# Routing ahead of the experts: where tokens are scaled, when low halves are taken, and when expert 1's weights are asked for

### Which function is being tuned?

```
h = layernorm(x) * (1 + ca) + sa
x = x + ga * attention(h, Wqkv, Wout)          # band of 128 keys, softmax
h = layernorm(x) * (1 + cb) + sb               # the routed rows
probs = softmax(h @ gate_w.T + gate_b); top_k(probs, 2)
for c in range(2):                             # first and second choice
    slot = idx * 640 + position among the tokens of this expert; dropped if position >= 640
    xbuf[slot] = h                             # scattered rows
    hmid = relu(xbuf[e] @ W1[e] + b1[e]); yb = hmid @ W2[e] + b2[e]
    y += yb[slot] * prob
x = x + gb * y
```

### Which lines change?

In the routing rounds of the chunks, the two whole-chunk operations of GpSimd (`route_scale`, `route_shift`) and VectorE's four-tile `norm_rows` into `h2` are gone; VectorE now makes the same rows in two passes of `scalar_tensor_tensor`, a tile each: `part_scale` (subtract the mean, times the scale row; step 5) and `part_modulate` (times the reciprocal deviation, plus the shift row; step 6). For the early half of the last chunk `part_scale` moves from step 14 to 15 and `part_modulate` from step 15 to 16. In the steps 15 and later of the last chunk `attn_low_part` stands ahead of `normalise` instead of behind it. The late half's turn (`route_part_transposes(NC + 1)`) is made in the middle of the second tile of expert 0's first down product. Two of the four high and low splits of expert 1's weights are made half an expert earlier; one `finish` moves into the hidden loop. On the synchronous queue the weights of expert 1 are asked for right behind the first part of expert 0's rows, and `b2B` once the second part has landed.

```diff
--- before.py
+++ after.py
@@ -277,16 +277,16 @@
 
                 return c if c == LAST and name in LATE_NAMES else c - 1
 
-            ROUTE_AT = {"stats": 4, "rstd": 5, "norm": 6, "scale": 6, "shift": 7, "token": 8, "pack": 9, "low": 9,
+            ROUTE_AT = {"stats": 4, "rstd": 5, "scale": 5, "shift": 6, "token": 8, "pack": 9, "low": 9,
                         "turn": 11, "logits": 12, "softmax": 13, "exp": 13, "top": 13, "counts": 15, "slots": 16, "send": 16}
-            LAST_AT = {"stats": 4, "rstd": 5, "norm": 5, "scale": 6, "shift": 7, "token": 7, "pack": 8, "low": 8,
+            LAST_AT = {"stats": 4, "rstd": 5, "scale": 5, "shift": 6, "token": 7, "pack": 8, "low": 8,
                        "turn": 9, "logits": 10, "softmax": 10, "exp": 11, "top": 11, "counts": 12, "slots": 12, "send": 13}
 
             def route_at(c):
                 return LAST_AT if c == LAST else ROUTE_AT
 
             OUT_AT = 12
-            EARLY_AT = {"add": 13, "stats": 14, "rstd": 15, "modulate": 15, "pack": 16, "low": 16, "turn": 17, "logits": 18}
+            EARLY_AT = {"add": 13, "stats": 14, "scale": 15, "rstd": 15, "modulate": 16, "pack": 16, "low": 16, "turn": 17, "logits": 18}
             LATE_OUT = {16: (0, 1), 17: (2, 3), 18: (4,)}
             SEND_AT = {13: (0, 1, 2), 14: (3, 4, 5), 15: (6,), 16: (7,)}
 
@@ -337,8 +337,8 @@
              probT_ready, cur_ready, prev_ready, pv_done, attn_hi, attn_lo, k_halo, v_halo) = (sem(n) for n in (
                  "scores_done", "merged", "maxed", "exp_done", "rinv_ready", "norm_ready", "pt_done", "probT_ready", "cur_ready", "prev_ready", "pv_done", "attn_hi", "attn_lo",
                  "k_halo", "v_halo"))
-            x2_ready, r_stat, r_mv, r_var, r_rstd, r_xn, r_scaled, r_h2, r_pack_hi, r_pack = (
-                sem(n) for n in ("x2_ready", "r_stat", "r_mv", "r_var", "r_rstd", "r_xn", "r_scaled",
+            x2_ready, r_stat, r_mv, r_var, r_rstd, r_xn, r_h2, r_pack_hi, r_pack = (
+                sem(n) for n in ("x2_ready", "r_stat", "r_mv", "r_var", "r_rstd", "r_xn",
                                  "r_h2", "r_pack_hi", "r_pack"))
             r_soft, r_exp, r_count, r_lift, r_send, sent = (
                 sem(n) for n in ("r_soft", "r_exp", "r_count", "r_lift", "r_send", "sent"))
@@ -364,15 +364,6 @@
 
                 if r < NC:
                     eng.wait_ge(prev_ready, H * r + 2)
-
-            def route_scale(eng, r):
-
-                eng.wait_ge(r_xn, r)
-                eng.tensor_tensor(h2[:], h2[:], modrow[:, batch(r - 1), 2:3, :].to_broadcast([P, TILES, D]), ALU.mult).then_inc(r_scaled, 1)
-
-            def route_shift(eng, r):
-                eng.wait_ge(r_scaled, r)
-                eng.tensor_tensor(h2[:], h2[:], modrow[:, batch(r - 1), 1:2, :].to_broadcast([P, TILES, D]), ALU.add).then_inc(r_h2, 1)
 
             def route_low(eng, r):
                 c, t0, nt, rows_out = route_round(r)
@@ -785,8 +776,7 @@
                             if ft == 3:
                                 pe.wait_ge(late_free, 1)
                             up_product(pe, 0, 0, 0, ft)
-                        down_product(pe, 0, 0, 0)
-                        route_part_transposes(NC + 1)
+                        down_product(pe, 0, 0, 0, lambda: route_part_transposes(NC + 1))
                         route_logits(NC + 1)
                         pe.wait_ge(rows_turned, 2)
                         for ft in range(FT):
@@ -975,9 +965,11 @@
                             if k_ == FT - 1:
                                 route_pack(NC + 1)
                                 route_part_h2T(NC + 1)
+                                split_high(act, 1, 1, 0)
                                 route_exp(NC + 1)
+                                split_high(act, 1, 1, 1)
                             if k_ == 2 * FT - 1:
-                                for i in range(4):
+                                for i in range(2, 4):
                                     split_high(act, 1, 1, i)
 
                     act.wait_ge(c_loaded, 16 * B)
@@ -1070,7 +1062,7 @@
 
                         new, old = i < H or not last, i >= 1 and (i <= H or not last)
                         for stage, unit, there in ((merge, i, new), (invert_sum, i - 1, old), (row_max, i, new),
-                                                   (normalise, i - 1, old)):
+                                                   (attn_low_part, i - 4, last and i > H - 2), (normalise, i - 1, old)):
                             if there:
                                 stage(c, unit)
 
@@ -1206,8 +1198,11 @@
 
                     def part_stats(r):
                         c, t0, nt, rows_out = route_round(r)
-                        dve.wait_ge(x2_ready, 2 * c + r - NC + 1)
+                        dve.wait_ge(x2_ready, 2 * r if r < NC else 2 * c + r - NC + 1)
                         norm_stats(dve, c * TILES, stats[1], meanvar[1], r_stat, r_mv, r, range(t0, t0 + nt))
+
+                    def part_scale(r):
+                        c, t0, nt, rows_out = route_round(r)
                         dve.wait_ge(r_mv, r)
                         for s in range(t0, t0 + nt):
                             op = dve.scalar_tensor_tensor(h2[:, s, :], x[:, c * TILES + s, :], meanvar[1][:, s, 0:1],
@@ -1236,10 +1231,10 @@
                                 keep_k(c, (i - LAG) // 2)
                             if i == 12 and not last:
                                 keep_v(c, 0)
-                            softmax_step(c, i, last)
                             if last and i == EARLY_AT["logits"]:
                                 route_softmax(NC)
-                            if last:
+                            softmax_step(c, i, last)
+                            if last and i <= H - 2:
                                 attn_low_part(c, i - 4)
                             if last and i == EARLY_AT["logits"]:
                                 route_top(NC)
@@ -1248,10 +1243,11 @@
                             if last and i == at["slots"]:
                                 route_slots(c)
                             if not first and i == at["stats"]:
-                                dve.wait_ge(x2_ready, 2 * c)
-                                norm_stats(dve, (c - 1) * TILES, stats[1], meanvar[1], r_stat, r_mv, c)
-                            if not first and i == at["norm"]:
-                                norm_rows(dve, (c - 1) * TILES, h2, meanvar[1], rstd[1], r_rstd, r_xn, c)
+                                part_stats(c)
+                            if not first and i == at["scale"]:
+                                part_scale(c)
+                            if not first and i == at["shift"]:
+                                part_modulate(c)
                             if not first and i == at["token"]:
                                 route_tokens(c)
                             if not first and i == at["top"]:
@@ -1260,6 +1256,8 @@
                                 add_attention(c, 0)
                             if last and i == EARLY_AT["stats"]:
                                 part_stats(NC)
+                            if last and i == EARLY_AT["scale"]:
+                                part_scale(NC)
                             if last and i == EARLY_AT["modulate"]:
                                 part_modulate(NC)
                                 route_tokens(NC)
@@ -1290,6 +1288,7 @@
                         hidden_low(dve, 0, 0)
                         hidden_low(dve, 0, 1)
                         part_stats(NC + 1)
+                        part_scale(NC + 1)
                         for k_ in range(2, FT):
                             hidden_low(dve, 0, k_)
                             if k_ == 5:
@@ -1302,19 +1301,22 @@
                         route_top(NC + 1)
                         lift_base(NC + 1)
                         route_slots(NC + 1)
+                        for i in range(2):
+                            split_low(dve, 1, 1, i)
                         for k_ in range(FT, 2 * FT):
                             hidden_low(dve, 0, k_)
                         dve.wait_ge(b2_loaded, 16)
                         first_batches(dve, 0)
                         finish(dve, 0, 0, 0)
                         turn_first_part(dve, 2)
-                        for i in range(4):
+                        for i in range(2, 4):
                             split_low(dve, 1, 1, i)
                         first_batches(dve, 1)
-                        for g in range(1, 3):
-                            finish(dve, 0, 0, g)
+                        finish(dve, 0, 0, 1)
                         for k_ in range(2 * FT, UG):
                             hidden_low(dve, 0, k_)
+                            if k_ == 2 * FT + 3:
+                                finish(dve, 0, 0, 2)
                         turn_part(dve, 1, 1, 0)
                         first_batches(dve, 2)
                         finish(dve, 0, 0, 3)
```

(17 more changed lines are left out.)

### What does the profiler show before the change?

How to read it: one execution, slowest core, us unless ns; L and a number is a source line. 1 busy time by engine, 2 the same in 40 slices (tenths; PEclk the granted TensorE clock), 3 DMA queues, 4 the chain that set the end, 5 groups by cost and what they waited for, 6 DMA issues and landing times.

```text
span 1152.1 us, 25519 instructions
## 1 busy us (share of the span) xinstructions
PE 1096.0 (95%) x9548; PEld 719.4 (62%) x9548; DVE 810.3 (70%) x1739; ACT 679.0 (59%) x1892; POOL 512.0 (44%) x555
## 2 busy tenths in 40 slices
PE   6999999999999999999998898899999999999996
PEld 3455655655655655655655566565867768585865
DVE  6776586586586596586577687697777868686855
ACT  5677476476476476477476564537374654637361
POOL 2243264364364364265255465344344442524342
PEclk9999999999999999999999999999999999999999
DMA  9743000100000000000200001674355373634000
GB/s 332 142 158 127 20 1 20 38 2 25 34 1 24 33 2 29 28 1 25 77 24 33 20 18 48 174 148 73 98 99 140 65 155 82 150 104 87 22 21 9
DMA packets 109715, 77.46 MB, mean 67 GB/s; under 512 B 72842, under 2 KB 100634, under 8 KB 109340
## 3 DMA queue, kind: packets, MB, share of 16 engines
q1 hardware_dynamic: 98844, 54.32, 19.4%
q0 software_dynamic: 10752, 21.54, 6.4%
HBM read 49.99 MB, written 33.78 MB: 73 GB/s over the span
## 4 chain that ended last, share of the span: by engine, by line
PE 78%; issue 6%; POOL 5%; ACT 5%; DVE 4%; DMA 1%; SPq 0%; ACTq 0%; POOLq 0%; DVEq 0%
PE up L1611 17%; PE down L1635 17%; PE gen L565 11%; PE gen L579 6%; PE gen L656 6%; PE score L602 5%; PE pt L613 5%; PE pv L633 5%; PE pv L640 3%; ACT prob L874 2%; POOL probT_split L1382 1%; POOL h L371 1%; POOL probT_split L1384 1%; ACT probT L882 1%; ACT h L842 1%
## 5 line engine op out<-in xcount | busy, mean ns | idle before, releaser
L1661 ACT ACTIVATE hid<-up,b1T 128x512 f16<-128x512 f32 (+1 forms) x192 | 120.8, 629 | 179.0 <-PE up L1611 172.2
L1635 PE MATMUL down<-w,hid 128*128 128x256 f16 x1920 | 214.5, 273 | 5.4 <-issue 3.1
L1382 POOL TENSOR_SCALAR_AFFINE_SELECT probT_split<-probT 128x512 f32<-128x512 f32 x128 | 101.1, 790 | 261.9 <-ACT probT L882 257.8
L1611 PE MATMUL up<-xT,w 128*128 128x512 f16 (+1 forms) x1152 | 212.3, 345 | 3.8 <-issue 2.4
L1635 PEld LDWEIGHTS down<-w,hid 128*128 128x128 f16 x1920 | 186.8, 98 | 32.2 <-issue 4.7
L565 PE MATMUL gen<-hT,big 128*128 128x512 f16 x768 | 185.1, 380 | 7.4 <-ACT h2T L908 4.3
L874 ACT ACTIVATE prob<-score,negmax 128x128 f32<-128x128 f32 x512 | 180.7, 373 | 0.9 <-DVE negmax L1058 0.7
L1611 PEld LDWEIGHTS up<-xT,w 128*128 128x128 f16 x1152 | 113.0, 98 | 98.1 <-issue 4.8
L1757 POOL DMA_INDIRECT out<-y,tail x80 | 85.6, 1070 | 190.4 <-DVE y L1707 176.8
L1677 DVE TENSOR_TENSOR hid<-hid 128x512 f16<-128x512 f32 (+1 forms) x192 | 112.7, 604 | 62.9 <-ACT hid L1662 43.6
L882 ACT ACTIVATE probT<-pt 128x512 f32<-128x512 f32 x128 | 76.8, 600 | 97.1 <-PE pt L613 96.1
(11 more groups left out here) (166 smaller groups left out, 1551.4 us busy)
## 6 DMA issues: line engine op xcount, KB each, us to landing
slot_inputs<-empty_row SPq DMA_DIRECT2D x80, 129.5 KB, 2.5
raw<-slot_inputs SPq DMA_DIRECT2D x28, 320.0 KB
big<-in_L_ffn_W SPq DMA_DIRECT2D x28, 256.0 KB
big<-in_L_ffn_W SPq DMA_DIRECT2D x7, 1024.0 KB
out<-x SPq DMA_DIRECT2D x7, 512.0 KB
x<-in_L_attn_x SPq DMA_DIRECT2D x1, 3072.0 KB, 23.3
kept<-out,tail POOLq DMA_INDIRECT x80
out<-y,tail POOLq DMA_INDIRECT x80
```

Of the source, the lines that this page charges most:

```text
L1382: pool.affine_select(out=probT_split[:, h % 2, :, 1], in_=probT[:, h % 2], pattern=[[0, TILES], [1, P]], compare_op=ALU.is_ge, fill=zero, ...
L1611: mm = pe.matmul(bank, w1[:, par, kd, a, ft * P:(ft + 1) * P], part_rows(e, n, xT[:, par, b * KD + kd, :]), start=(i == 0), stop=(i == 5))
L1635: mm = pe.matmul(down[bank][:, s, :], hid[:, ft, a, t * P:(t + 1) * P], w2[:, par, ft, b, :], start=(i == 0), stop=(i == 3 * FT - 1))
L1661: act.activation(part_rows(e, n, hid[:, ft, 0, :]), bank, ACT.Relu, scale=1 / W_SCALE, bias=bias).then_inc(hid_hi, 1)
```

### How fast was the old version?

| | |
|---|---|
| median of 3 runs | 1151.08 us (1148.5 to 1152.78) |
| profiled execution | 1154.04 us, span 1152.1 us |
| TensorE matmul busy | 1096.0 us (95%) |
| VectorE busy | 810.3 us (70%) |
| ScalarE busy | 679.0 us (59%) |
| GpSimd busy | 512.0 us (44%) |
| chain that ended last | PE 78%; issue 6%; POOL 5%; ACT 5%; DVE 4%; DMA 1% |

### What was predicted before the run?

TensorE was taken to bound the kernel, the change only closing gaps ahead of experts 1 to 7. The terms 2.5 + 1.5 + 1.5 + 2 + 1 = 8.5 us gave 1142.5, rounded to 1143 us, range 1137 to 1150.

### What happened to the run time?

The changed kernel takes 1148.72 us in the median of 20 runs (1147.34 to 1152.88), the kernel before 1151.74 us (1148.5 to 1157.88). 8.5 us were forecast, and 1143 us with a range of 1137 to 1150. The time lies in the range, the gain is about a quarter of the forecast one.

The account below looks back on a forecast made before the run.

Parts of the forecast that it names:

- the step that counted 2.5 us for the chunks and 1.5 us for the last chunk: Chunks' routing rounds: GpSimd losing scale and shift shortens TensorE's waits, net of VectorE's added passes; 2.5 us, plus 1.5 us.
- the turn was to stop waiting for GpSimd's low half: Last chunk: the turn's 1.09 us wait for GpSimd's low half should go and neighbouring gaps shrink; 1.5 us.
- The early half's order: Near 693 us: scaling later and the low half before normalisation shorten TensorE's 2.58 us idle; 1.5 us.
- somewhat late: Allowance within the early half's 1.5 us: its rows come somewhat late when scaled later.
- The handoff of the early half's rows to expert 0: From 725 us: turn inside the product, 3 MB no longer behind the second part's loads; 2 of 4.3 us.
- the danger that the forecast named: 694 to 713 us: 2 MB of weights delay expert 0 by 6 us, VectorE's passes felt too; 1157 us, slower 0.05.
- Earlier splits of expert 1's weights and hidden halves: In expert 0, ahead of expert 1: earlier splits and hidden halves give 1 us more.

### Why the gain was a quarter of the forecast

The main cause lies in the step that counted 2.5 us for the chunks and 1.5 us for the last chunk. Moving a scale and a shift off GpSimd was to free the splits of probabilities that TensorE waited for, and it did: those waits fell by 5.2 us. But VectorE took the work over in two passes (subtract the mean and scale; multiply by the reciprocal deviation and shift), and its low half of the attention output, which TensorE needs as well, stands behind them: the waits for it rose by 4.7 us. Idle time ahead of the weighted values went from 11.5 to 11.1 us. With the rounds put back as they were, the kernel took 0.9982 of the time before instead of 0.998, that is 0.2 us more, where 4 us were forecast. With the second pass made on 8 of 256 columns the ratio was 0.9942, 4.4 us less than the changed kernel's, and five of the new waits, 2.7 us, were gone. So VectorE's second pass eats most of what GpSimd's relief brings, shown by that run.

The first pass takes more of it. The wait of 2.08 us for the low half in the last but one chunk is in all six profiles that have this pass at step 5, that with the small second pass too. It is in neither profile that has VectorE's one pass at step 6. No run moved the first pass by itself; that it is the cause is read from the timelines, where the low half stands straight behind it (570.25 to 572.6 us). One chunk earlier the pass took 1.66 us instead of 2.43, TensorE had 1.0 us more of other products and a wait of 0.4 us in that place, and nothing waited for the low half.

The step had the direction of both effects and missed their size: it put the added passes at 2 us a chunk from 0.43 us a tile, and they took 0.53 and 0.65 us a tile, 29.8 us in seven rounds instead of 10.3, or 2.8 us a chunk. They are longer beside GpSimd's splits: four tiles of the first pass took 2.43 us at 570.3 us and four of the second 2.41 us at 489.9 us, where two splits ran beside them, against 1.66 us for four of the first pass at 484.9 us, where one began as the pass ended. The Trainium skill, SBUF — State Buffer, "Who interferes with whom", says that a VectorE instruction with two inputs in SBUF contends with a GpSimd instruction that reads SBUF. The trace agrees, with these three numbers. More telling than the sum of added work is the place: in each of the first five routed chunks one wait of 0.52 to 0.63 us behind the second pass stands where the splits had waits of 0.61 and 0.18 us (0.82 us in one).

In the last chunk the turn was to stop waiting for GpSimd's low half, since the scale and shift were out of its way. It waited 1.09 us before and after. The low half waits for ScalarE's copy of the rows, and not for GpSimd to be free, as the row of the kernel before says:

```profile
664.79 3.08 POOL L380 TENSOR_TENSOR packed<-h,packed 128x1024 f16<-128x1024 f32 x1 [1.75 <-ACT packed L902]
```

GpSimd was idle for 1.75 us ahead of it, and is so in the changed kernel. The 1.5 us for this chunk came to nothing: from the scores near 645 us to the last transposes ahead of 694 us it takes 48.30 us before and 48.29 us after.

The early half's order, scaling later and the low half ahead of normalisation, was given 1.5 us. The wait at 697 us did shrink by 1.64 us, and a wait of 1.25 us for the same rows' low half came 6 us later, where the forecast had allowed for "somewhat late". What this part changes beyond 0.4 us is the clock: both profiled executions with the old order fell to a low clock right behind that wait, none of the six with the new one did. Still its worth in the time is 0.2 us in the middle (a ratio of 0.9982 with the order put back, against 0.998). In the profiles what it gains ahead of expert 0, 2.3 us, is gone by expert 1, since the execution with the old order was spared the low clock at expert 0's second part; whether the other executions go the same way is not shown.

The handoff of the early half's rows to expert 0 was given 2 us, for weights and bias rows no longer behind the last loads. No such gain shows. The loads do land sooner, but what is asked for earlier is in the way earlier. The chain of work of the changed kernel:

```profile
714.11 2.85 DMA slot_inputs<-hT,send
...
719.33 1.65 SPq L1534
...
721.51 2.31 DMA raw<-slot_inputs
```

and of the kernel before:

```profile
716.73 2.33 DMA slot_inputs<-hT,send
...
722.41 4.66 DMA raw<-slot_inputs
```

Landing takes 2.35 us less, the scatter 0.5 us more, and one of the eight issues 1.65 us instead of 0.45. (Such an issue, of 1.72 us, also came with the queue's order put back, so it is not the weights' doing alone.) Over all profiled kernels, it took from the early half's `send` to the product of the second part 16.1, 15.5, 17.1, 17.1 and 17.1 us with weights asked for early and 16.8, 15.6 and 15.5 us with weights asked for late, the 16.8 being the kernel before; the scatter took 2.3 us in all three of the latter, and 2.3 to 4.0 us in the former. So the danger that the forecast named, 2 MB passing with the early half's scatter, is what happened, at up to 1.7 us and not at 6. Removing TensorE's 1.12 us wait inside this handoff gave nothing, for the rows' arrival ends it: two idle stretches of 1.12 and 1.47 us became one of 3.19.

Earlier splits of expert 1's weights and hidden halves were given 1 us. With them and the late half's turn put back the kernel took 1153.56 us, 3.8 us more. But the splits live on the early weights: with only the queue's order put back it took 1156.26 us, as ScalarE waits 13.7 us for weights ahead of an exponential that routing needs. With the queue's order and these all put back it took 1150.0 us, so both together, which were given 2 + 1 = 3 us, are worth about 1 us. Asking for the weights early without using them early took longer (a ratio of 1.0013) than doing neither (0.9989). Between the two profiles of before and after, the stretch from the second part to expert 1 differs by 3.2 us; a run-to-run part of that can't be told apart.

What stays open is how the 2.3 us divide. Put back singly, the rounds, the early order, and queue with splits give 0.2, 0.2 and 1.0 us in the middle, all with intervals wider than that. By these intervals (an estimate that combines those of two ratios) the rounds bring 2 us at most where 4 were forecast, and queue with splits 2.6 where 3 were; for the early order the 1.5 us are not ruled out. What is settled is the rounds, and that VectorE's second pass is the larger part of why.

### What carries over to other kernels?

Before work moves from one engine to another, list which results of the receiving engine the bottleneck waits for right behind the new place, chunk by chunk: waits of 6.2 us for GpSimd and 4.9 us for VectorE became 1.0 and 9.6 us here, and 2.08 us of that came in one chunk in which TensorE had less other work. An early request for data helps only with an early user for it, and its bytes should pass where nothing on the critical chain transfers. Where TensorE has a few idle stretches of 2 to 3 us, count what the clock adds, and do not read a gain of some microseconds from one pair of profiles.

### What did the runs show of the hardware?

The low clock comes as an event that mostly has the same price. The 18 products at expert 0's second part took 4.06 us at full clock, in two profiles, and 5.58 to 5.75 us otherwise, in six: 1.5 to 1.7 us each time. The profile of one kernel shows none before the last 10 us (queue, turn, splits and `finish` all put back), the changed kernel's shows one, that of before two, and that with the small second pass three, two of them in the chunks. The levels are two: in 740 to 744 us of the kernel with the queue put back, after 7.88 us of idle, the granted clock was 0.50, which is 1.2 of 2.4 GHz. The Trainium skill, TensorE: Matmul & The Clock Gate, "What's actually happening", names the same two levels. The trace agrees.

It is not settled by the wait ahead of it. A wait of 2.56 us at 729 us was followed by full clock, one of 2.65 us at 727 us in another kernel by 0.57; and the same wait of 2.08 us for VectorE's low half, ending near 571 and 573 us, was followed by 0.57 in one kernel and by 1.00 in the changed one. In the 20 executions of the changed kernel, the two with mean clocks of 0.993 and 0.991 took 1152.8 and 1152.9 us, and the other 18, with 0.994 to 0.997, took 1147.3 to 1150.5 us. Within these 18 the clock does not order the times: 1150.5 us came with 0.997. So the slowest executions go with this event, the rest of the spread is not explained by it, and an edit that removes a wait may be paid by how often the clock falls as well as by the wait.
